# A decoder layer: row maxima of the last steps carried by transfers, heads turned by transposes, the last normalisations read out of PSUM, and a new order of work

### Which function is being tuned?

```python
def attention(x, W_dq, W_uq, W_dkv, W_uk, W_uv, W_o):      # 16 heads of 8
    k_eff = (W_dq.T @ W_uq.T @ W_uk).reshape(nh, hs, n_kvl)
    v_eff = jnp.transpose((W_uv.T @ W_o.T).reshape(n_kvl, nh, hs), (1, 0, 2))
    c_kv = x @ W_dkv.T
    q = (x @ W_dq.T @ W_uq.T).reshape(B, T, nh, hs)
    attn = jnp.einsum('bhql,bkl->bhqk', jnp.einsum('bqhd,hdl->bhql', q, k_eff), c_kv) / sqrt(hs)
    attn = softmax(where(causal, attn, -inf))
    y_lat = jnp.einsum('bhqk,bkl->bhql', attn, c_kv)
    return jnp.einsum('bhql,hld->bqhd', y_lat, v_eff).reshape(B, T, C)

def cross(x, mem, Wq, Wkv, Wout, bout):
    q, (k, v) = x @ Wq, split(concat((mem, x), 1) @ Wkv)
    dots = where(j > i + 512, -inf, q k^T * 8 ** -0.5)      # per head
    return (softmax(dots) v) @ Wout + bout

def ffn(x, Win, bin_, W1, b1, W2, b2, Wout, bout):
    s = jnp.einsum('btd,dm->btm', x, Win) + bin_
    h = relu(s[..., None] * W1 + b1)
    return (jnp.einsum('btmh,mh->btm', h, W2) + b2) @ Wout + bout

x = layernorm(x + attention(x, ...))            # x [4, 256, 128]
x = layernorm(x + cross(x, ctx_1024, ...))      # ctx_1024 [4, 512, 128]
x = layernorm(x + ffn(x, ...))
```

### What was edited?

- Steps 20 to 31 turn their maxima with two products instead of eight; ScalarE negates them with one instruction of 12 rows by 256 columns instead of two of 3 rows by 512, and two transfers carry the rows to their places under the queries.
- The bank of heads holds two groups in each half (before three and one), so the columns of the values are laid out anew; "norm" makes four transposes of 128 by 128 in place of four products with rows of the identity, and VectorE divides in two instructions instead of one.
- For the last batch ("on the spot") TensorE adds the residual into the bank, VectorE takes the moments out of the bank and applies them, and GpSimd forms only the reciprocal root; before, VectorE added the residual, GpSimd formed root and offset in four instructions, and ScalarE applied them.
- The ones of the spread keys come from one more product ("edge"), so that one instruction copies a bank out where two did. The six fills of `qk` go from VectorE to GpSimd.
- Between and behind the folds of the weights stand nine products of zeros in place of four. The scheduler has other estimates, ranks and earliest steps, and fills shorter gaps, and more of them, with products of zeros once no scores are left.

```diff
-VALUES_AFTER = (4, 6, 8)
+VALUES_AFTER = (1, 4, 6)
...
-VG, VJ = 3 * (HS + 1), 10 * (HS + 1)
+VG, VJ = 2 * (HS + 1), HG * 2 * (HS + 1)
...
-LATE = [(("qk", 0), 0), (("qk", 1), 0), (("qk", 2), 3), (("v1", 0), 0), (("qk", 3), 6), (("v1", 1), 0), (("m", 0), 2),
-        (("vm", 0), 13), (("m", 1), 4), (("vm", 1), 13), (("m", 2), 11), (("vm", 2), 11), (("m", 3), 25),
-        (("vm", 3), 23)]
+LATE = [(("qk", 0), 0), (("qk", 1), 0), (("qk", 2), 0), (("v1", 0), 2), (("qk", 3), 5), (("v1", 1), 0), (("m", 0), 9),
+        (("vm", 0), 10), (("m", 1), 10), (("vm", 1), 15), (("m", 2), 14), (("vm", 2), 22), (("m", 3), 15),
+        (("vm", 3), 26)]
...
+COST = {"start": 9200, "loaded": 14000, "rep_hold": 200, "p_rep": 4.0, "p_qk": 0.5, "p_v2": 3.5, "p_norm": 0.0,
+        "s_ahead2": 2200, "t_ahead2": 1300, "s_ahead": 1300, "t_ahead": 800, "slack": 300, "lat": 200, "switch": 110,
+        "load": 90, "window": 0, "borrow": 400, "gap": 500, "fill": 115, "filled": 0.6, "filled_last": 0.85,
+        "gap_last": 250, "pv_soon": 300, "pv_few": 4, "pv_left": 3, "pv_hold": 0, "p_misc": 0.0, "p_late": 3.5,
+        "p_mlp": 2.2, "p_behind": 3.0, "p_pv": 0.5, "p_pv_on": 3.0, "p_row": 0.0, "p_switch": 0}
...
 def in_place(t):
 
-    return True
+    return t < 20
 
 
 def low_on_dve(s):
 
     return s[0] == "qk" and s[1] < B
+
+
+def on_the_spot(s):
+
+    return s[0] in ("wo", "mo") and s[1] == UNIT_ORDER[-1] - B
...
+    def plan_has_pv():
+        return len(pv_order) > 0
+
     def fill(gap):
 
         k = min(range(FREE_BANKS), key=lambda k: (free_at[k], -k))
-        n = int(min(gap, 4000) * COST["filled"] // COST["fill"])
+        share = COST["filled"] if maxima or exps or not plan_has_pv() else COST["filled_last"]
+        n = int(min(gap, 4000) * share // COST["fill"])
...
+            return 32 * sum(1 for x in range(t + 1) if group(x) == group(t) and not in_place(x))
...
+        def send_rows(engine, t):
+
+            g = group(t)
+            for r in range(2):
+                rows = PARTS * 2
+                dst = qk[HALF * r:HALF * r + PARTS, unit(t) % B, 2 * g:2 * g + 2, 0, :]
+                engine.dma_start(dst, shift_rows[rows * r:rows * (r + 1), t % ROWBUFS, :]).then_inc(rows_in[g], 16)
...
+                if s[0] == "rows":
+                    sem_, value = emptied(("shift", s[1]))
+                    sp.wait_ge(sem_, value)
+                    send_rows(sp, s[1])
...
+            nc.gpsimd.memset(edge_ones, 1.0).then_inc(spread_ready, 1)
+            nc.gpsimd.memset(edge.rearrange("p (r c) -> p r c", r=2)[:, :, 0:PARTS], 1.0 / STRIP).then_inc(spread_ready, 1)
...
+            for u in range(1, B):
+                ones_under(nc.gpsimd, qk[:, u, :, 1, :]).then_inc(qk_ones, 1)
+                zeros_under(nc.gpsimd, qk[:, u, :, 0, :]).then_inc(qk_ones, 1)
...
+                    if on_the_spot(s):
+                        nc.gpsimd.tensor_scalar_add(vpe[:, :], moments[:, :, 1], EPS).then_inc(pool_step, 1)
+                        steps += 1
+                        pool.wait_ge(pool_step, steps)
+                        nc.gpsimd.tensor_tensor(rstd[:, :], vpe[:, :], minus_half[:, :], ALU.pow).then_inc(rstd_ready, 1)
+                        if s[0] == "wo":
+                            add_bias("wo", s[1])
+                        continue
...
+                    if what == "shift" and in_place(s[1]):
                         t = s[1]
                         for r in range(2):
                             rows = half(qk[:, unit(t) % B, 2 * group(t):2 * group(t) + 2, 0, :], r, PARTS)
                             last = nc.scalar.activation(rows, half(m, r, PARTS).rearrange("k (a t) -> k a t", a=2), ACT.Copy, scale=-1.0)
+                    elif what == "shift":
+                        t = s[1]
+                        if t >= ROWBUFS and not in_place(t - ROWBUFS):
+                            act.wait_ge(rows_in[group(t - ROWBUFS)], rows_landed(t - ROWBUFS))
+                        last = nc.scalar.activation(shift_rows[:, t % ROWBUFS, :], m[0:PARTS * HG, 0:T], ACT.Copy, scale=-1.0)
...
-                        act.wait_ge(bias_ready, 1)
-                        nc.scalar.activation(qk[:, 0, s[1], 0, :], m[:, 0:T], ACT.Copy)
-                        last = nc.scalar.activation(qk[:, 0, s[1], 1, :], m[:, T:], ACT.Identity, bias=ones_bias[:, 0:1])
+                        last = nc.scalar.activation(qk[:, 0, s[1]], m.rearrange("k (a t) -> k a t", a=2), ACT.Copy)
...
-            for u in range(1, B):
-                ones_under(nc.vector, qk[:, u, :, 1, :]).then_inc(qk_ones, 1)
-                zeros_under(nc.vector, qk[:, u, :, 0, :]).then_inc(qk_ones, 1)
-            dve.wait_ge(wa_in, 16)
-            ident = wa_sb[:, WA["ident"]:WA["ident"] + P]
-            nc.vector.tensor_reduce(ones_bias[:, :], ident.rearrange("p (r c) -> p r c", r=2)[:, :, 0:PARTS], axis=AX.XY,
-                                    op=ALU.add).then_inc(bias_ready, 1)
...
-                        o = m[:, 0:QT * NH * (HS + 1)].rearrange("p (q n r) -> p q n r", q=QT, r=HS + 1)
-                        link(nc.vector.reciprocal(rsum[:, u % 2, :, :], o[:, :, :, HS]))
-                        sums = rsum[:, u % 2, :, :].unsqueeze(3).to_broadcast([P, QT, NH, HS])
-                        dst = y[:, u % 2, :, :].rearrange("p i (h d) -> p i h d", h=NH)
-                        nc.vector.tensor_tensor(dst, o[:, :, :, 0:HS], sums, ALU.mult).then_inc(dve_misc_done, 1)
+
+                        o = m.rearrange("p (n j r) -> p n j r", n=2 * QT, j=HG)[:, :, :, 0:VG]
+                        o = o.rearrange("p n j (g r) -> p n j g r", r=HS + 1)
+                        sums = rsum[:, u % 2].rearrange("p (n j g) -> p n j g", j=HG, g=2)
+                        link(nc.vector.reciprocal(sums, o[:, :, :, :, HS]))
+                        dst = y[:, u % 2, :, :].rearrange("p i (n g j d) -> p (i n) j g d", n=2, g=2, j=HG)
+                        for g in range(2):
+                            last = nc.vector.tensor_tensor(dst[:, :, :, g], o[:, :, :, g, 0:HS],
+                                                           sums[:, :, :, g].unsqueeze(3).to_broadcast([P, 2 * QT, HG, HS]), ALU.mult)
+                        last.then_inc(dve_misc_done, 1)
...
+                            rows = m[:, 0:QT * C].rearrange("p (n c) -> p n c", n=QT)
+                            row_moments(rows)
+                            dve.wait_ge(rstd_ready, n + 1)
+                            for i in range(QT):
+                                nc.vector.tensor_scalar(x1[:, b, i, :], rows[:, i, :], moments[:, i, 0:1], rstd[:, i:i + 1], ALU.subtract,
+                                                        ALU.mult).then_inc((dve_misc_done, applied[what])[i], 1)
+                            continue
...
-            keep_warm(2, bank(5))
+            keep_warm(3, bank(6))
...
+            def add_rest(s, m):
+
+                if on_the_spot(s):
+                    what, b = s[0:2]
+                    pe.wait_ge(*((x1b_ready, order_of["ln1"][("ln1", b)] + 1) if what == "wo"
+                                 else (x2b_ready, order_of["wo"][("wo", b)] + 1)))
+                    for i in range(QT):
+                        nc.tensor.matmul(m[:, i * C:(i + 1) * C], ident, x1b[:, b, i, :], start=(i == 0), stop=False,
+                                         skip_group_check=True)
...
+                        at, second = VJ * j + VG * g, g % 2
+                        end = at + (VG if k == 0 and not second else HS + 1)
+                        at -= (HS + 1) * second
+                        o = heads[STRIP * j:STRIP * j + end - at, T * (g // 2):T * (g // 2) + T][:, q0:]
                         a, r = j // 2, j % 2
                         weights = probs[:, tile_no[(t, k)] % PRING, r, a * (T - q0):(a + 1) * (T - q0)]
-                        last = nc.tensor.matmul(o, v[:, at:end], weights, start=(k == 0 and g in (0, NG - 1)),
-                                                stop=(k == len(key_tiles(t)) - 1 and g >= NG - 2), skip_group_check=True)
+                        last = nc.tensor.matmul(o, v[:, at:end], weights, start=(k == 0 and not second),
+                                                stop=(k == len(key_tiles(t)) - 1 and second == 1), skip_group_check=True)
...
+                            parts = max_s[:, t % ROWBUFS, qt]
+                            if in_place(t):
+                                for a in range(2):
+                                    for r in range(2):
+                                        last = nc.tensor.matmul(half(m, r, PARTS)[:, a * T + qt * P:a * T + (qt + 1) * P],
+                                                                parts[:, r, :, a], ident_b[:, :], start=True, stop=True)
+                            else:
+                                last = nc.tensor.matmul(m[0:PARTS * HG, qt * P:(qt + 1) * P], parts.rearrange("p r k a -> p (r k a)"),
```

(46 more changed lines are left out.)

75 lines of the change are left out of this document (40 added, 35 removed).

### What did one profiled run look like?

One profiled execution on the slowest core, in us unless ns is written; L12 is line 12 of the kernel. 1 busy time (PEld: TensorE's weight loads), 2 busy tenths in 40 slices (PEclk: granted clock), 3 DMA queues, 4 the chain that ended last, 5 costly groups with the idle time before them and its releaser, 6 DMA issues.

```text
span 268.7 us, 7856 instructions
## 1 busy us (share of the span) xinstructions
PE 243.7 (91%) x3037; PEld 150.3 (56%) x3037; DVE 193.8 (72%) x422; ACT 193.1 (72%) x412; POOL 106.0 (39%) x286
## 2 busy tenths in 40 slices
PE   8989998979999998899999999999999999998680
PEld 5676676758785654354555546544446455556440
DVE  1899991956868998979878897699878776544101
ACT  3263888867879786689987888789977987682131
POOL 7203597595745253721125222523321540412301
PEclk9997999979999997899999999999999997979757
DMA  4917888793997746370000000253000000000000
GB/s 103 372 60 146 245 143 122 241 175 58 285 157 155 115 133 104 118 119 3 4 0 2 2 0 4 91 104 47 2 0 2 23 2 0 5 20 2 20 0 20
DMA packets 20358, 21.53 MB, mean 80 GB/s; under 512 B 1185, under 2 KB 18017, under 8 KB 20193
## 3 DMA queue, kind: packets, MB, share of 16 engines
q1 hardware_dynamic: 20176, 20.90, 35.3%
q10 hardware_dynamic: 144, 0.13, 0.2%
HBM read 11.85 MB, written 9.18 MB: 78 GB/s over the span
## 4 chain that ended last, share of the span: by engine, by line
PE 56%; ACT 15%; DVE 13%; issue 8%; POOL 7%; ACTq 0%; POOLq 0%; DVEq 0%
PE psum L1200 15%; ACT probs L865 8%; PE psum L1157 8%; PE psum L1137 5%; PE psum L1124 5%; DVE pm L971 3%; PE psum L1292 2%; PE psum L1300 2%; PE psum L1140 2%; PE psum L1212 2%; DVE pm L973 2%; PE psum L1139 2%; ACT ctxT_sb L901 2%; PE psum L1060 2%; ACT qk L899 2%
## 5 line engine op out<-in xcount | busy, mean ns | idle before, releaser
L865 ACT ACTIVATE probs<-psum 128x512 f32<-128x512 f32 (+1 forms) x256 | 117.2, 571 | 11.1 <-PE psum L1157 9.5
L971 DVE TENSOR_REDUCE pm<-psum 128x1 f32<-128x512 f32 x128 | 79.3, 682 | 9.8 <-PE psum L1137 9.7
L973 DVE TENSOR_REDUCE pm<-psum 128x3 f32<-128x384 f32 x128 | 63.2, 549 | 8.9 <-PE psum L1124 8.6
L1200 PE MATMUL psum<-probs,v 128*9 128x256 f32 (+5 forms) x1024 | 64.9, 369 | 1.9 <-POOL probs L799 1.7
L899 ACT ACTIVATE qk<-psum 3x512 bf16<-3x512 f32 x64 | 37.4, 584 | 15.0 <-PE psum L1212 14.6
L1200 PEld LDWEIGHTS psum<-probs,v 128*9 128x9 f32 (+2 forms) x1024 | 28.1, 99 | 19.5 <-issue 5.8
L1137 PE MATMUL psum<-km,qk 51*128 51x512 bf16 x128 | 34.5, 388 | 1.2 <-ACT qk L899 0.4
L1157 PE MATMUL psum<-qk,km 51*128 51x256 bf16 x256 | 32.9, 272 | 1.9 <-ACT probs L865 0.7
L799 POOL TENSOR_SCALAR_AFFINE_SELECT probs<-probs 128x512 f32<-128x512 f32 x32 | 20.2, 639 | 33.0 <-ACT probs L865 33.0
L1157 PE MATMUL psum<-qk 51*128 51x256 bf16 (+1 forms) x256 | 32.1, 252 | 0.8 <-ACT probs L865 0.4
L1124 PE MATMUL psum<-neg,unit_b 64*128 64x256 bf16 (+1 forms) x256 | 32.0, 258 | 0.0
(11 more groups left out here) (117 smaller groups left out, 346.2 us busy)
## 6 DMA issues: line engine op xcount, KB each, us to landing
qk<-scr_qk SPq DMA_DIRECT2D x14, 384.0 KB, 6.9
km<-scr_m SPq DMA_DIRECT2D x8, 384.0 KB, 8.2
scr_qk<-spl SPq DMA_DIRECT2D x7, 384.0 KB, 2.6
scr_qk<-spl SPq DMA_DIRECT2D x21, 128.0 KB, 2.5
scr_m<-spl SPq DMA_DIRECT2D x4, 384.0 KB, 2.6
ctxT_sb<-ctxT SPq DMA_DIRECT2D x1, 1024.0 KB, 6.7
scr_m<-spl SPq DMA_DIRECT2D x4, 256.0 KB, 2.9
wb_sb<-wb SPq DMA_DIRECT2D x1, 642.0 KB, 4.6
```

The costliest lines, as they stand in the source:

```text
L865: nc.scalar.activation(probs[:, ring % PRING, r, 0:cols], bank_of(s)[:, 0:cols], ACT.Exp, scale=SCALE).then_inc(exp_done, 1)
L971: nc.vector.tensor_reduce(pm[:, place, 1 + 4 * qt:2 + 4 * qt], m, axis=AX.X, op=ALU.max).then_inc(reduced, 1)
L973: nc.vector.tensor_reduce(pm[:, place, 2:5], own_blocks(m), axis=AX.X, op=ALU.max).then_inc(reduced, 1)
L1200: last = nc.tensor.matmul(o, v[:, at:end], weights, start=(k == 0 and g in (0, NG - 1)), stop=(k == len(key_tiles(t)) - 1 and g >= NG - 2) ...
```

### How fast was the old version?

| of the profiled execution | |
|---|---|
| its time, its span | 270.45 us, 268.7 us |
| TensorE matmuls busy | 243.7 us (91%) |
| VectorE, ScalarE, GpSimd busy | 193.8, 193.1, 106.0 us |
| shares of the chain that ended last | PE 56%, ACT 15%, DVE 13%, issue 8%, POOL 7% |
| 120 to 160 us: PE, DVE, ACT busy; granted clock | 38.81, 34.68, 35.19 us; 1.00 |
| 200 to 240 us: PE, DVE, ACT busy; granted clock | 38.44, 27.82, 33.29 us; 0.94 |
| 240 to 257 us: PE, DVE, ACT busy; granted clock | 13.95, 4.06, 4.01 us; 0.80 |
| 257 to 269 us: PE, DVE, ACT busy; granted clock | 4.64, 1.64, 2.56 us; 0.64 |
| GpSimd's idle time before it splits the first maxima, at 23.05 us | 14.50 us |

### Faster or slower?

Faster: a run takes 3.8% less time than it did.

| | before | after |
|---|---|---|
| median (lowest to highest), us | 268.83 (268.12 to 269.94) | 260.92 (257.89 to 263.90) |
| ratio of the comparable runs | | 0.962 (0.953 to 0.971) |
| profiled execution: time, span, us | 270.45, 268.7 | 259.63, 257.1 |
| mean granted clock in it | 0.937 | 0.964 |

What follows compares the result with a forecast made beforehand. TensorE was taken to bound the middle, a chain of dependent work over all engines the start and end. The sum was 268.1 - 2.5 - 2 - 3 = 260.6 us, with a range of 255.5 to 266.5 us.

Steps and rivals of the forecast that it cites:

- The start: Start of the kernel: query fills on GpSimd let VectorE subtract 1.9 us earlier; with fewer spreading copies, 2.5 us saved.
- fewer copies in the spreading: Spreading before the first scores: one copy per bank instead of two gives up to another microsecond.
- The middle: Steps 20 to 31: 3.6 us off TensorE, over 7 us off ScalarE, part becoming waiting; 2 us counted, transposes included.
- The end: End of the kernel: last two normalisations save 2.4 us, more products of zeros about 0.6 us; 3 us counted.
- The clock at the end: Last batch's feed-forward part, at granted clock 0.50: more products of zeros may give back about 0.6 us.
- The strongest way to a slower kernel: Last 12 steps: transferred maxima arrive late, TensorE stands about 1 us in each; 272 us with a worse order.

### Why the sum was right and its terms were not

**The main cause.** At like clock (times read off a straight line of time against granted clock, at 0.96, where two kernels differ clearly from about 1.1 us on) the kernel is 7.2 us faster, 266.5 to 259.3 us, and the largest single part of that, 4.0 us, comes from two changes that gain nothing apart: the row maxima of the last 12 steps carried by transfers, and the new order of work. Put into the old kernel alone, the transfers gave 267.0 us and the new order 269.1 us; both together gave 262.5 us. The ratios to the kernel before say the same: 1.017 for the transfers and 1.009 for the order, which would multiply to 1.026, and 0.982 (0.970 to 0.995) for both. With the transfers alone taken back from the new kernel it took 3.8 us more at like clock, with the order alone taken back 3.3 to 4.4 us more, by which runs the line is laid through. The traces show where: the last three cross-attention units took 112.9 us before, 108.9 to 110.2 us with only one of the two, and 103.2 to 104.9 us with both. And they show how: in the old order the transfers took 4.6 us off TensorE's busy time in these units, but it stood 1.6 us more; in the new order they took off 3.9 us, and it stood 2.1 us less. The freed time became idle time in the one order and a shorter kernel in the other. The last unit is 35.0 to 36.9 us in every kernel with transfers and 38.6 to 39.2 us in every one without.

What the transfers take away can be counted: 72 of 256 small products on TensorE (12.9 us busy before, 7.6 + 3.4 us after, so 1.9 us less) and 9.7 us of ScalarE (64 writes of 584 ns before; 40 of 584 ns and 12 of 359 ns after). With them the last reduction of maxima comes 16 to 21 us ahead of the last drain, without them at most 14 us. With the transfers alone in the old kernel the gain of the units (3.1 us) was given back at the end: the last stretch grew from 25.5 to 28.4 us, at a mean granted clock of 0.67. Why the new order lost 2.6 us in the old kernel was not taken apart.

Of the other 3.2 us, the layout of the heads with the transposes is 1.9 us (1.2 us by a line through fewer runs); the new start and the last normalisations gave nothing that these runs resolve; the rest is not assigned.

**The start, predicted at 2.5 us: wrong.** The prediction said that VectorE's fills of the queries and keys hold its first subtraction back, and that moved to idle GpSimd they would free it 1.9 us earlier. With the whole start put back alone the kernel took 259.0 us at like clock, against 259.3 us. The step that failed is that a fill on GpSimd leaves VectorE free. The subtraction did start 1.5 us earlier (12.38 instead of 13.85 us), but the cast behind it, 0.43 us by itself, took 1.02 us and ended 0.27 us after GpSimd's last fill; three more kernels with the new start had it at 1.00 to 1.03 us. With the old layout put back, whose profiled execution had the operands ready at 10.03 us, the same cast took 4.58 us and again ended 0.28 us after the last fill. There TensorE stood 4.2 us and began the spreading at 15.46 us; with the old start put back, in an execution with an equally quick beginning, it stood 3.6 us and began at 15.06 us, so moving the fills had gained nothing. The fills end at 13.86 us on GpSimd and at 13.9 us on VectorE before. In the kernel after, the spreading began at 15.10 instead of 15.83 us, so 0.7 of the 1.9 us were left. In that execution the blocked cast was hardly the last wait: VectorE had the low parts ready at 14.93 us, and TensorE was at the products of the values from 14.11 us until the spreading, without a gap.

The Trainium skill, page "SBUF — State Buffer", section "Who interferes with whom", says that VectorE in its two-port mode and GpSimd contend for one pair of ports, and that the later one is fully blocked. These traces agree, and go further than one instruction: with the old layout put back the cast stood through five fills in a row.

The second half of the term, fewer copies in the spreading, was mis-aimed too. With the old order in the new kernel the spreading took 5.0 us instead of 4.15 us, because TensorE sets its pace and had got a seventh product per stage. What brought the first maxima from 22.8 to 20.5 us was mostly the new order, which puts the first scores behind three spreading stages instead of eight: with the old start, the new order brought them to 21.1 us alone and to 21.4 us together with the transfers. Where such a head start goes, one execution of each cannot say. The fifth drain came at 129.14 us in the kernel after and at 129.10 us with the old start put back, but at 126.5 us in the kernel with the last normalisations put back, which starts as the one after does; and the clock differed (0.91 over 80 to 120 us in the kernel after).

**The middle, predicted at 2 us: too small by more than half.** The term was 3.6 us off TensorE (72 products of 0.05 us) and over 7 us off ScalarE, less what becomes waiting on the transfers. The count of products and ScalarE's part were right (9.7 us measured). TensorE's part was sized wrong: the busy time of these products fell by 1.9 us, as the two that are left in a step take 0.14 us each. The waiting was wrong too: TensorE waited for a transferred row 0.4 us in the whole kernel after. And the term left out that the gain depends on the order: nothing in the old one, about 4 us in the new one. Why TensorE's whole busy time in the last three units fell by 3.9 to 4.6 us with the transfers, more than these products account for, was not taken apart. The layout of the heads and the transposes, in the same term, were worth 1.2 to 1.9 us by themselves at like clock; the busy time of turning the heads fell from 8.2 to 5.1 us. Together with transfers and order the middle is worth 5 to 6 us.

**The end, predicted at 3 us: too large.** Each of the two last normalisations was to save 1.2 us. With both put back the kernel took 259.25 us at like clock, the same as with the change within 1.1 us. The 1.15 us behind the last projection were there (5.0 instead of 6.15 us to the end), but the residual, taken off VectorE, came back as 0.85 us of products on TensorE right ahead of the projection, on the same path; the prediction left this out. The other normalisation lies beside the feed-forward part of the batch before it, whose copies the chain follows at that time. The clock at the end did rise, from 0.74 to 0.90 over the last stretch, mostly through the order (0.85 with the new order alone in the old kernel, 0.76 with the old order put back in the new one), and was used: that stretch now holds the feed-forward part of two batches instead of one in 24.6 instead of 25.5 us. So this gain shows in the units before it, from which the work was moved.

**The strongest way to a slower kernel** was to be late transfers. With the transfers alone in the old kernel it was indeed 1.7% slower, though not by waiting for rows: the last unit was 3.7 us shorter, and the loss came at the end, with a lower clock.

In sum 260.6 us was predicted and 260.92 us measured, and the nearness is luck, owed to terms of opposite error: 2.5 us at the start and about 2.7 us at the end that were not there, against 3 to 4 us more in the middle. The interplay of order and transfers, from which most came, was in the prediction only as a reason for its width.

What stays open: why the new order costs the old kernel 2.6 us, whether the transfers in the old order cause the lower clock or only met it, and how the layout's gain splits between the transposes and the values. The part values do not add up, since each was measured with all others present.

### What carries over to other kernels?

Where a list scheduler fixes one order for all engines, a removed piece of work and a new order are one change: test them apart and together before crediting either. Before work is moved to an idle engine, ask what port it shares with the engine on the path; a fill on GpSimd held up VectorE's cast until the last fill was done. Taking an addition off one engine saves nothing if it returns as a product in the same chain.

### What did the hardware show that was not expected?

VectorE's cast of 128 by 512 elements took 0.43 us alone and 1.02, 1.26 and 4.58 us beside GpSimd's fills, and came free within 0.3 us of the last one each time. Its subtraction ahead of the cast, with one operand in PSUM, took 0.69 us beside the same fills, as long as without them (0.67 to 0.69 us).

The start does not always run alike. In four profiled executions (new order alone, transfers alone, old start put back, old layout put back) two products of 128 by 256 float32 took together 0.59 us, as here with the old start put back (the timeline of TensorE, then a window of the same execution):

```profile
9.53 0.59 PE L1329 MATMUL psum<-xT_sb,w 128*128 128x256 f32 x2
...
15.06 2.79 PE L1340 MATMUL psum<-spl,km 32*128 32x256 bf16 x18 [3.61 <-DVE spl L1054]
```

```profile
20.00:40.00 20.00, 18.20 (x283) 14.06 (x282) 13.82 (x34) 14.01 (x32) 9.53 (x28) 0.86 0.69 124
```

In the kernel after the same two took 1.06 us. The quicker beginning bought nothing there: TensorE then stood 3.6 us for VectorE, and the granted clock went to its lower level, 1.2 GHz, from about 16 us for 10 us. In the execution with the 4.58 us cast TensorE stood 4.2 us, and the clock stayed low for 24 us; the first drain came at 47.9 us instead of 41.2 us:

```profile
24.00:28.00 4.00, 4.00 (x32) 2.98 (x29) 2.13 (x5) 1.31 (x3) 1.55 (x5) 0.50 1.13 159
28.00:32.00 4.00, 4.00 (x44) 2.53 (x41) 2.00 (x4) 2.09 (x4) 1.35 (x2) 0.50 1.11 160
```

TensorE is busy all of these 8 us and still at the lower clock. The page "TensorE: Matmul & The Clock Gate" of the Trainium skill (Part 1: The HAM clock gate) says that the throttled state is the default and that activity releases it. The fall behind TensorE's idle time agrees with that here, but idle time is not all: with the transfers and the new order in the old kernel the clock was 0.50 from 20 to 36 us, though between 7 and 24 us TensorE had stood for at most 0.93 us at a time. Why it stayed low for so long was not taken further. What it costs shows at the first drain. Between 12 and 44 us TensorE was at the lower clock for 3.4 us in the kernel after, 10.2 us with the old start put back, 17 us with transfers and order in the old kernel and 24 us with the old layout put back, and the first drain came at 41.2, 42.9, 46.1 and 47.9 us.
